# Side work of VectorE laid out by a table, the bias of the output projection moved into the residual, and constant matmuls in the opening

### Which function is being tuned?

```python
# x: (8, 2048, 1024) f32, one batch element per core; 16 heads of width 64, 8 experts
mod = (silu(c) @ wmod).reshape(8, 6, 1, -1)
sa, ca, ga, sb, cb, gb = (mod[:, i] for i in range(6))
ga, gb = (sign(g) * maximum(abs(g), 0.25) for g in (ga, gb))   # sign is +1 at 0
h = layernorm(x) * (1 + ca) + sa
Q, K, V = h @ wq + bq, h @ wk + bk, h @ wv + bv   # reshaped to (B*16, 2048, 64): 128 rows per head
attn = softmax(Q @ K.T / sqrt(64)) @ V
o = attn.reshape(B, S, E) @ wo + bo + h
x = x + ga * (layernorm(o) * gamma + beta)
h = layernorm(x) * (1 + cb) + sb
g = softmax(h @ gate_w + gate_b)                  # 8 experts
w = where(g >= 0.1, g, 0);  w = w / sum(w)
x = x + gb * sum_e w[:, e] * (h @ expert_w[e] + expert_b[e])
```

### What does the change do?

- VectorE's side work no longer stands at written steps. A list for each stage, with costs and a model of the steps' times, gives each piece the first step at which it fits ahead of the next eviction (side_steps); ScalarE's rstd and GpSimd's work follow that table. Centre and scale are separate pieces, the gate's arithmetic is in four.
- The layernorm of the new x (new_stat, new_centre, new_scale) of tiles 0 to 3 is deferred: it is read back from DRAM into xin in stages 11 to 13. h2 has two buffers.
- All evictions of K and V are VectorE's again (VALUES is empty).
- Units M 3, 4 and 5 move from stages 2, 3 and 14 to stages 4, 6 and 10. The gate unit takes 11 tiles in place of 12.
- The bias row is no longer a matmul of each O unit (tiles 1 to 15): two R units spread it over 128 partitions once, and a DMA that accumulates adds it to hb. GpSimd's addition of beta to xr becomes such a DMA as well.
- In the opening V (0, 2) comes ahead of V (0, 1), 5 and 6 matmuls of constants are put in, and SyncE's gamma, beta and xr loads wait for the last weight half, w_in0.

```diff
-GATED = 12
+GATED = 11
...
-        u += [("V", 0, 1), ("V", 0, 2), ("V", 0, 3), ("Q", 0, 2), ("Q", 0, 3)]
+        u += [("V", 0, 2), ("V", 0, 1), ("V", 0, 3), ("Q", 0, 2), ("Q", 0, 3)]
...
             if h == 2:
-                u += [("M", 3, 0), ("M", 3, 1)]
+                u = [("R", 0, 0), ("R", 0, 1)] + u
+            if h == 4:
+                u = [("M", 3, 0), ("M", 3, 1)] + u
+            if h == 6:
+                u = [("M", 4, 0), ("M", 4, 1)] + u
+            if h == 10:
+                u += [("M", 5, 0), ("M", 5, 1)]
         else:
             u += [("K", g, 2), ("K", g, 3)] + [("V", g, j) for j in range(4)]
-            if h == 3:
-                u += [("M", 4, 0), ("M", 4, 1)]
     if h == 14:
-        u += [("G", 0, 0), ("M", 5, 0), ("M", 5, 1), ("O", 13, 0), ("O", 13, 1)]
+        u += [("G", 0, 0), ("O", 13, 0), ("O", 13, 1)]
     if h in EARLY:
...
-SIZE = {"T": (8, 1), "C": (8, 1), "Q": (16, 2), "K": (16, 2), "V": (8, 2), "O": (9, 2), "B": (8, 2), "M": (1, 1),
-        "E": (8, 2), "G": (NFC * GATED, 2)}
+SIZE = {"T": (8, 1), "C": (8, 1), "Q": (16, 2), "K": (16, 2), "V": (8, 2), "O": (8, 2), "B": (8, 2), "M": (1, 1),
+        "R": (1, 1), "E": (8, 2), "G": (NFC * GATED, 2)}
 BLOCKS = STEPS // 2
+
+
+def size_of(u):
+    return 9 if u[:2] == ("O", 0) else SIZE[u[0]][0]
...
+DEFERRED = 4
+TURNS = list(range(DEFERRED, 10)) + [0, 1, 10, 2, 3, 11] + list(range(12, NT))
...
+COST = {"stat": 1.6, "pre_stat": 1.6, "new_stat": 1.6, "clamp": 2.2, "spread": 1.5,
+        "gate_max": 0.8, "gate_sum": 1.2, "gate_keep": 1.3, "gate_part": 1.3}
+EVICT = {"Q": 0.8, "K": 0.8, "C": 0.8, "T": 0.8, "M": 0.8, "R": 0.8, "B": 0.8, "V": 0.8, "O": 0.8,
+         "E": 0.9, "G": 0.5}
+
+
+LAG = {"centre": ("stat", 6), "pre_scale": ("pre_stat", 6), "new_scale": ("new_stat", 6),
+       "gate_sum": ("gate_max", 4)}
+SLACK = 0.3
+AFTER = {}
+
+
+VALUES = []
+
+
...
+def side_steps():
+
+
+    due = [0.0] * (NSTEP + 1)
+    for k in range(len(FIRST), len(ORDER)):
+        u = ORDER[k]
+        if u not in VALUES:
+            due[2 * ENDS[k] + 2] += 2.2 if u[:2] == ("M", 5) else EVICT[u[0]] + (1.0 if u[0] == "Q" and u[2] % 2 == 1 else 0.0)
+    for n in range(8, NSTEP, 8):
+        due[n] += 0.8
+    at, free = dict(HEAD0), 0.0
+    left = [(h, p) for h in range(NT) for p in SIDE[h]]
+    for n in range(NSTEP):
+        free = max(free, CLOCK[n]) + due[n]
+        nxt = next((m for m in range(n + 1, NSTEP) if due[m] > 0.0), NSTEP)
+        while left:
+            h, p = left[0]
+            soon = STEPS * h + (2 if p[0] == "pre_stat" else 0)
+            soon = max(soon, AFTER.get(p, 0))
+            if p[0] in LAG:
+                what, lag = LAG[p[0]]
+                lag += 2 if p[0] == "new_scale" and p[1] < DEFERRED else 0
+                soon = max(soon, at[what, p[1] | 1 if what == "stat" else p[1]] + lag)
+            if p[0] in ("clamp", "spread"):
+                soon = max(soon, 2 * ENDS[UNIT["M", 2, 1]] + 3)
...
+            cost = COST.get(p[0], 1.35)
+            if n < soon or free + cost > CLOCK[nxt] + SLACK:
+                break
+            at[p] = n
+            free += cost
+            left.pop(0)
+    assert not left, left
...
-VALUES = [u for u in ORDER if u[0] in "KV" and u[1] in (1, 2) or u in (("K", 3, 0), ("K", 3, 1))]
...
-        q.wait_ge(sem["w_in2"], 16)
+        q.wait_ge(sem["w_in0"], 16)
...
+    def new_again(q, t):
+
+        if t < 2:
+            q.wait_ge(sem["hb_done"], NT - 1 + t)
+        else:
+            q.wait_ge(sem["h2_done"], TURNS.index(t - 2) + 1)
         q.wait_ge(sem["xn_out%d" % (t % 2)], 16 * (t // 2 + 1))
-        if t + 2 < NT:
-            q.dma_start(xr[t % 2][:, :], x_h.ap()[128 * (t + 2):128 * (t + 3), :]
-                        ).then_inc(sem["xr_in%d" % (t % 2)], 16)
+        q.dma_start(xin[t % 2][:, :], xn_h.ap()[128 * t:128 * (t + 1), :]
+                    ).then_inc(sem["x_in%d" % (t % 2)], 16)
...
     def x_and_beta(q, t):
-        if t < NT - 1:
-            q.wait_ge(sem["exp_done"], STEPS * (t + 1) + 28)
+        if t == 0:
+            q.wait_ge(sem["gamga_done"], 1)
+        if 2 <= t < 12:
+            q.wait_ge(sem["exp_done"], STEPS * (t + 1) + 16)
         q.wait_ge(sem["xr_in%d" % (t % 2)], 16 * (t // 2 + 1))
-        q.tensor_tensor(xr[t % 2][:, :], xr[t % 2][:, :], BETGA[:, :], ALU.add
-                        ).then_inc(sem["xrb_done"])
+        q.dma_start(xr[t % 2][:, :], BETGA[:, :], accum_op=ALU.add
+                    ).then_inc(sem["xrb_in%d" % (t % 2)], 16)
+
+    def bias_row(q, t):
+
+        if t == 1:
+            q.wait_ge(sem["unit_free"], UNIT[("R", 0, 1)] + 1)
+            q.wait_ge(sem["unit_free"], UNIT[("T", 0, 1)] + 1)
+        if t in (2, 3):
+            q.wait_ge(sem["unit_free"], UNIT[("T", 1, 1)] + 1)
+        if t >= 4:
+            q.wait_ge(sem["hT_in"], 32 * (t // 2 - 1))
+        if t >= 2:
+            q.wait_ge(sem["exp_done"], min(STEPS * (t + 1) + 6, NSTEP))
+        q.dma_start(hb[t % 6][:, :], bob[:, :], accum_op=ALU.add
+                    ).then_inc(sem["hbo_in%d" % (t % 2)], 16)
...
-                q.matmul(out, cols(ctx[g % 2], fc, 128),
-                         W[3][:, DM * fc + 512 * j:DM * fc + 512 * (j + 1)],
-                         start=(fc == 0), stop=False)
+                mm = q.matmul(out, cols(ctx[g % 2], fc, 128),
+                              W[3][:, DM * fc + 512 * j:DM * fc + 512 * (j + 1)],
+                              start=(fc == 0), stop=(fc == NFC - 1 and g > 0))
+                if fc == NFC - 1 and g > 0:
+                    mm.then_inc(sem["unit_done"])
                 yield
-            q.matmul(out, sel[:, :], cols(borow, j, 512), start=False, stop=True
+            if g == 0:
+                q.matmul(out, sel[:, :], cols(borow, j, 512), start=False, stop=True
+                         ).then_inc(sem["unit_done"])
+                yield
+        if kind == "R":
...
+        awake(q, 5)
         for n in range(3):
             scores(q, n)
-        for _ in units(q, FIRST[RINGED:]):
+        for _ in units(q, FIRST[RINGED:-1]):
+            pass
+        awake(q, 6)
+        for _ in units(q, FIRST[-1:]):
             pass
...
+        if kind == "R":
+            q.tensor_copy(cols(bob, j, 512), ps).then_inc(sem["unit_free"])
...
+            if g > 0:
+                q.wait_ge(sem["hbo_in%d" % (g % 2)], 16 * ((g + 1) // 2))
...
+    def newest(t):
+        return xin[t % 2] if t < DEFERRED else xr[t % 2]
+
+    def new_stat(q, t):
+        if t < DEFERRED:
+            q.wait_ge(sem["x_in%d" % (t % 2)], 16 * (NT // 2 + t // 2 + 1))
+        q.drain()
+        moments(q, lane_of(t), newest(t)).then_inc(sem["ln3_stat"])
+
+    def new_centre(q, t):
+        centre(q, lane_of(t), newest(t)[:, :], CBb[:, :])
+
+    def new_scale(q, t):
+        k = TURNS.index(t)
+        q.wait_ge(sem["ln3_rstd"], k + 1)
...
+            for what, t in (p for p in AT if AT[p] == n):
+                if what == "sum":
+                    accumulate(q, t)
+                if what == "stat":
+                    ln1_stats(q, t // 2, t % 2)
```

More of the change, by code:

```diff
@@ L108, in pace @@
         for u, w in zip(some, wide):
-            n = SIZE[u[0]][0]
+            n = size_of(u)
             for k in range(w):
@@ L117, with step_times @@
 QUOTA, ENDS = pace()
-SUMS = ([(0, s) for s in (13, 15, 17, 27, 29, 31)] + [(1, s) for s in (4, 6, 26, 28, 30)]
-        + [(2, s) for s in (2, 7, 9, 11, 13, 18, 20, 22, 26, 28)] + [(3, s) for s in (7, 9, 13)]
-        + [(4, 17), (4, 24)] + [(h, 24) for h in range(5, 11)])
+UNIT_US = {"T": 0.44, "C": 0.44, "Q": 1.74, "K": 1.74, "V": 1.73, "O": 1.73, "B": 1.73, "M": 1.05,
+           "R": 0.22, "E": 1.73, "G": 2.5}
+def step_times():
+    blocks = [1.15] * BLOCKS * NT
+    for k in range(len(FIRST), len(ORDER)):
+        u = ORDER[k]
+        first = ENDS[k - 1] + 1 if k > len(FIRST) else 0
+        for m in range(first, ENDS[k] + 1):
+            blocks[m] += UNIT_US[u[0]] / (ENDS[k] + 1 - first)
+    clock = [0.0]
+    for n in range(NSTEP + 8):
+        clock.append(clock[-1] + max(1.95, blocks[min(n // 2, BLOCKS * NT - 1)]) / 2)
+    return clock
@@ new lines, with side_lists @@
+CLOCK = step_times()
+DEFERRED = 4
+TURNS = list(range(DEFERRED, 10)) + [0, 1, 10, 2, 3, 11] + list(range(12, NT))
+def side_lists():
+    side = {h: [] for h in range(NT)}
+    side[1] = [("stat", 4), ("stat", 5), ("centre", 4), ("scale", 4), ("clamp", 0), ("spread", 0),
+               ("centre", 5), ("scale", 5), ("clamp", 1), ("spread", 1), ("sum", 24), ("sum", 25)]
+    side[2] = [("pre_stat", 0), ("sum", 26), ("pre_centre", 0), ("pre_scale", 0), ("sum", 27),
+               ("sum", 28), ("stat", 6), ("stat", 7), ("sum", 29)]
+    side[3] = [("pre_stat", 1), ("sum", 30), ("pre_centre", 1), ("pre_scale", 1), ("centre", 6),
+               ("scale", 6), ("centre", 7), ("scale", 7), ("sum", 31), ("sum", 32)]
+    for h in range(4, NT):
+        t = h - 2
+        g = h // 2 + 2
```

(192 more changed lines are left out.)

132 lines of the change are left out of this document (65 added, 67 removed).

### What does the profiler show before the change?

How to read it: one execution, slowest core, us unless ns; L and a number is a source line. 1 busy time by engine, 2 the same in 40 slices (tenths; PEclk the granted TensorE clock), 3 DMA queues, 4 the chain that set the end, 5 groups by cost and what they waited for, 6 DMA issues and landing times.

```text
span 1082.2 us, 22466 instructions; the slowest of 8 cores (1078.1 to 1082.2 us)
## 1 busy us (share of the span) xinstructions
PE 1016.5 (94%) x9028; PEld 512.4 (47%) x9028; DVE 650.2 (60%) x830; ACT 522.1 (48%) x630; POOL 100.3 (9%) x138
## 2 busy tenths in 40 slices
PE   0769998999999999999998999999999999999998
PEld 0345645445555455655544444444444444444443
DVE  5536676666765667656446458435653334847976
ACT  1127977899999999999997960000000000000000
POOL 1200102101011110000121121011010100000000
PEclk9789999999999999999999999999999999999999
DMA  8996845453242522403266555555022222010033
GB/s 250 200 185 221 159 135 157 128 114 84 80 112 76 118 70 73 105 31 80 54 115 123 83 92 108 165 78 78 1 39 39 35 44 78 1 63 15 1 156 155
DMA packets 84232, 105.63 MB, mean 98 GB/s; under 512 B 51969, under 2 KB 58113, under 8 KB 84130
## 3 DMA queue, kind: packets, MB, share of 16 engines
q0 software_dynamic: 23312, 42.03, 21.1%
q1 hardware_dynamic: 57698, 62.15, 20.4%
q10 hardware_dynamic: 3120, 0.01, 0.2%
HBM read 101.90 MB, written 16.78 MB: 110 GB/s over the span
## 4 chain that ended last, share of the span: by engine, by line
PE 85%; DMA 6%; DVE 3%; DVEq 3%; issue 1%; ACT 1%; POOL 1%; ACTq 0%; SPq 0%; POOLq 0%
PE P L740 39%; PE P L680 12%; PE P L661 11%; PE P L587 9%; PE P L598 5%; PE P L619 5%; DMA wv_sb<-wv 4%; DMA mod<-wmod 2%; PE P L630 2%; ACT PT L515 1%; DVE mod L806 1%; DVEq L922 1%; PE P L623 1%; DVEq L905 1%; PE P L555 0%
## 5 line engine op out<-in xcount | busy, mean ns | idle before, releaser
L515 ACT ACTIVATE PT<-P 128x1024 bf16<-128x1024 f32 x512 | 492.1, 1025 | 66.1 <-PE P L663 56.8
L1123 DVE SCALAR_TENSOR_TENSOR facc<-P,wgate,facc 128x1024 bf16<-128x1024 f32 x88 | 113.0, 1284 | 139.2 <-PE P L740 137.9
L680 PEld LDWEIGHTS P<-Vt,PT 128*128 128x128 bf16 x4096 | 140.1, 98 | 116.6 <-issue 116.3
L680 PE MATMUL P<-Vt,PT 128*128 128x65 bf16 x4096 | 170.7, 195 | 7.3 <-DVE ct L906 6.6
L740 PE MATMUL P<-wv_sb,h2T 128*128 128x512 bf16 x512 | 112.1, 379 | 0.0
L740 PE MATMUL P<-wk_sb,h2T 128*128 128x512 bf16 x512 | 111.3, 379 | 0.0
L740 PE MATMUL P<-wo_sb,h2T 128*128 128x512 bf16 x512 | 110.8, 379 | 0.0
L740 PE MATMUL P<-wq_sb,h2T 128*128 128x512 bf16 x432 | 94.2, 379 | 0.0
L661 PE MATMUL P<-Qn,Kt 64*128 64x512 bf16 x256 | 82.8, 385 | 2.0 <-DVE Qx L877 1.9
L663 PE MATMUL P<-Qx,Kt 64*128 64x512 bf16 x256 | 82.9, 385 | 0.0
L661 PE MATMUL P<-Qx,Kt 64*128 64x512 bf16 x256 | 82.2, 381 | 0.6 <-ACT PT L515 0.6
(11 more groups left out here) (147 smaller groups left out, 911.3 us busy)
## 6 DMA issues: line engine op xcount, KB each, us to landing
mod<-wmod POOLq DMA_DIRECT2D x32, 512.0 KB, 4.9
xin<-x SPq DMA_DIRECT2D x16, 512.0 KB, 5.2
mod<-wmod SPq DMA_DIRECT2D x16, 512.0 KB, 10.0
xr<-x SPq DMA_DIRECT2D x16, 512.0 KB, 4.6
xnew<-xr SPq DMA_DIRECT2D x16, 512.0 KB, 2.6
wq_sb<-ew POOLq DMA_DIRECT2D x16, 256.0 KB, 6.2
wk_sb<-ew POOLq DMA_DIRECT2D x16, 256.0 KB, 6.0
wv_sb<-ew POOLq DMA_DIRECT2D x16, 256.0 KB, 6.2
```

The lines of the kernel that those rows point to most:

```text
L515: q.activation(PT[n % 4][:, :], S[n % 3][:, :], AF.Exp, bias=-3.0, scale=0.125).then_inc(sem["exp_done"])
L680: mm = q.matmul(pv3[:, b, :], cols(PT[n % 4], 4 * i + b, 128), v4[:, h % 4, 2 * p + i, :], start=(p == 0 and i == 0 and b == 0), stop=(p = ...
L1123: q.scalar_tensor_tensor(acc, ps[:, :], w, acc, ALU.mult, ALU.add).then_inc(sem["job_free"])
```

### How fast was the old version?

| | |
|---|---|
| median of 3 runs | 1085.61 us (1084.9 to 1103.58) |
| the profiled execution | 1083.71 us, span of its slowest core 1082.2 us |
| TensorE busy | 1016.5 us (94%) |
| VectorE busy | 650.2 us (60%) |
| ScalarE busy | 522.1 us (48%), 492.1 us of it the 512 exps |
| GpSimd busy | 100.3 us (9%) |
| chain that ended last | PE 85%, DMA 6%, DVE 3%, DVE's sequencer 3% |

### Faster or slower?

Change in run time: -0.88%.

The changed kernel takes 1075.71 us (median of 4 runs, 1074.59 to 1077.85) against 1085.77 us, a ratio of 0.9912 with a 95% interval of 0.9891 to 0.9933: 0.9% faster, where 2.1% was forecast. The time lies inside the stated range, near its slow end, but the gain is 10 us and not 23, so that of the three cases it is "within 2%", which had 0.42, and not "faster by over 2%", which had 0.54. In some executions, of the kernel before and of the experiments, the cores of one die ran at a lower clock and took longer (in one of the kernel before, at 0.946 to 0.969, 1105.99 us): the medians are over all executions, the ratios and their intervals over the undisturbed ones alone.

A forecast was written before the change was run, and what follows sets the result against it. It took the clean attention stages as bound by TensorE and ScalarE almost equally. Terms 10 + 5 + 2 - 3.5 + 4 + 4 = 21.5 us off, plus 1.5, made 23 us; it predicted 1062.5 us, range 1050 to 1077.

The forecast's parts named there:

- within 2%: Whole kernel: the case that its time stays within 2% of the kernel before, given a chance of 0.42.
- faster by over 2%: Whole kernel: the case that it gets over 2% faster than the kernel before, given a chance of 0.54.
- TensorE's waits behind crowded evictions in stages 2 to 5: Early stages: about 13 us lost as evictions stand behind VectorE's side work; moving it gives 10 us back.
- The bias matmuls: O units: bias matmuls of about 0.22 us, on the path in 26 units; dropping them saves 4 of 5.7 us.
- The clamp and the gate's arithmetic in stage 14: Stage 14, gate to first expert unit: 6.1 us lost to this VectorE work, 5 of them saved.
- M units in stages 4, 6 and 10: The moved units crowd these stages and free stage 3: nine squeezed units for five, 3.5 us back.
- the opening, stage 0 and stage 1: Start of the kernel: 4 us off for the opening and 2 us off for side work in stages 0 and 1.
- the later stages have room: Later stages: they can take the side work moved out of earlier ones, as VectorE is busy 60%; no cost given.
- almost equally: Attention stages: TensorE and ScalarE bind them about alike where they run clean, 32.7 us a stage.
- Stage 15 and the lesser load of ScalarE: Stage 15 and ScalarE's reduced work: 1.5 us off, added to the sum of the other terms.
- The rival: Stages 1 to 13: late K and V evictions and accumulating DMAs add 2.5 us each, about 1095 us; no separate chance.

### Why was the prediction wrong?

The main cause of the measured gain is that VectorE's side work in the early stages no longer stands ahead of the evictions. Stages 1 to 4 took 160.0 us before and 143.4 after (stages 2 and 3 alone 15 us less). With the same pieces put as early as they may go in stages 2 and 3, and nothing else changed, these two took 90.1 us in place of 66.5 and the whole kernel 1098.95 us in place of 1075.71. So the placing in gaps is needed for the gain: without it the two stages are longer than the 81.5 us of the kernel before, although VectorE has less to do in them.

How the gain divides between placing and less work was not measured. VectorE was busy 56.8 us of stages 2 and 3 before and 44.7 after, as the layernorms of the new x and some sums left them. The evictions of K and V taken off ScalarE are 3.9 of the 16.6 us of stages 1 to 4: with them put back the four stages took 147.3. Two pairs of M units left stages 2 and 3, for stages 4 and 6. They stay within stages 2 to 6, which took 182.0 us before and 168.5 after, so that 13.5 us of gain are left with the same M units in them.

A look at VectorE's timeline of the kernel before, in stage 3, shows how crowding cost time:

```profile
202.40 1.29 DVE L918 SCALAR_TENSOR_TENSOR u<-pre,mv,GAMGA 128x1024 f32<-128x1024 bf16 x1
207.32 1.29 DVE L923 SCALAR_TENSOR_TENSOR xr<-u,rstd,xr 128x1024 f32<-128x1024 f32 x1 [3.64 <-ACT rstd L467]
208.70 0.70 DVE L911 BATCH_NORM_STATS2 st<-xr 128x6 f32<-128x512 f32 x1
...
210.37 1.28 DVE L806 SCALAR_TENSOR_TENSOR mod<-mod,s_col,mod 128x1024 f32<-128x1024 f32 x1
```

and the chain of waits there, a little later, goes on so:

```profile
216.65 0.29 ACT lnv L464
...
218.03 0.60 ACT Vt L478
218.76 1.02 PE P L598 x4
```

VectorE stands 3.64 us for an rstd that ScalarE's order has behind its exps, and then has moments, sums and the moments of the next pair in a row. ScalarE in turn waits for the last of these moments ahead of its eviction of V, and TensorE's single shared bank is not free until then. The table puts six steps between moments and scale.

The prediction point by point:

- TensorE's waits behind crowded evictions in stages 2 to 5, forecast 10 us off: right in mechanism and too small. The four stages together gave 15.6 us, with five units squeezed into one block in them before and five after. The bias matmuls and the evictions taken off ScalarE are in that number.
- The clamp and the gate's arithmetic in stage 14, forecast 5 us off: right, the stage gave 6.8. With the clamps of M 5 put back into it the stage still took 35.4 us against 40.5 before, so the gate's split and placed arithmetic, one tile fewer in the gate and the rest of that stage's new order give 5.1, the clamps' leaving 1.7, each to about 1 us, which is what this stage scatters by.
- M units in stages 4, 6 and 10, which crowd them, forecast 3.5 us back: stages 6 and 10 grew by 2.0 and 3.5, and stage 4 did not grow. Stage 10 was the dearer: with its pair of M units put back into stage 14 it took 32.7 us and not 36.3. Two clamps' work goes with that pair of units; moving it out of stage 14 saved 1.7 us there and cost 3.6 here.
- **The step that failed most: the opening, stage 0 and stage 1, forecast 6 us off (4 for the opening, 2 for side work).** Stage 1 gave 1.6 us, but stage 0 ended 4.8 us later than before. No run shows the 4 us of the opening; the runs show 2.4 us in its place. A useful unit filled the wait for the second half of wv (2.99 us before, 0.88 now, on the slowest core of each), the granted clock was 1.00 from 76 to 84 us, and TensorE reached the transposes of the second pair of tiles 2.4 us sooner. This lead was lost at once. The diff also puts eight sums over rows of wmod into stage 0 in place of six; the fourth comes at step 21 and not 27, its row took 10.3 us from issue (92.11 us) to landing, and VectorE held the evictions of Q behind it. From those transposes to the end of stage 0 the changed kernel took 26.5 us and the kernel before 19.6. With six sums, at their old steps, this stretch took 19.6 us again, and the kernel 1071.53 us. SyncE's gamma, beta and x loads now cross these rows, but that is the smaller part: with the loads early again the stretch took 23.1 us, against 24.8 to 26.5 in five kernels with them late. The prediction gave the side work of stages 0 and 1 a gain, and did not ask whether the rows that it reads would be there.
- **A term that was missing: the deferral of four layernorms, with 5.3 us in stages 11 and 12.** The prediction said that the later stages have room, as VectorE is busy 60%, and gave the deferral no cost. It takes work out of stages 2 to 5, but the pieces come back with a DMA in front of each. With the read-back replaced by a tile already in SBUF, stage 11 took 33.0 us in place of 35.2 and stage 12, with 34.9, stayed inside its scatter of 34.6 to 35.6. So about 2 us are the read-back. The rest stays open: what stands there is VectorE's wait of 1.6 to 2.1 us for the transpose that frees an h2 buffer.
- The bias matmuls, forecast 4 us off: mis-sized. The clean stages 5, 7, 8, 9 and 13 together gave 0.8 us, though two matmuls less stand in each; at the prediction's 0.22 us for one that would be 2.2. The single matmul was priced about right: in stage 8 two of the exps of ScalarE started 1.29 us after the one before them, in the steps of the O units, and these became 1.08 to 1.12. What took the rest back was not tried. It is not that ScalarE was at its limit. Its rows in stage 8, first two exp groups (the first from the kernel before, right behind an rstd, the second from the changed kernel), then engine by engine the whole stage of the changed kernel:

```profile
397.66 3.75 ACT L515 ACTIVATE PT<-P 128x1024 bf16<-128x1024 f32 x4
...
376.21 16.07 ACT L709 ACTIVATE PT<-P 128x1024 bf16<-128x1024 f32 x16
...
359.70:392.10 32.40, 32.15 (x431) 19.44 (x431) 22.85 (x40) 31.18 (x36) 2.82 (x4) 1.00 0.70 163
```

An exp takes 1.02 us and overlaps the next. The four behind the rstd start about 0.91 us apart, as ScalarE catches up; the sixteen start 1.00 us apart, two to a block of 2.0 us. So ScalarE could go faster there, and TensorE, busy 32.15 of 32.40 us, is what these rows leave to set the pace. That the two bind "almost equally", as the prediction has it, is too strong.

- Stage 15 and the lesser load of ScalarE, forecast 1.5 us off: too small. Stage 15 gave 0.5, and the evictions off ScalarE 3.9, which are in the number of stages 1 to 4.
- The rival, that the accumulating DMAs and the K and V evictions on VectorE add a wait of 2.5 us to each stage: it did not happen. VectorE waited for the DMA of the bias row once, on three of the eight cores, by 1.0 us at most, and for that of beta never; with the evictions back on ScalarE the kernel was not faster.

The sum of the medians is then: stages 2 to 5 -15.6, 14 -6.8, 1 -1.6, 15 -0.5; 0 +4.8, 6 and 10 +5.5, 11 and 12 +5.3, and -0.2 for 7 to 9 and 13: -9.1, beside -8.3 at the end of stage 15 and -10 in the measured time of the slowest core. That the total came into the stated range owes something to luck: 5.6 us more than forecast in stages 2 to 5 stand against 9.2 us less in the opening and stages 0 and 1.

### What carries over to other kernels?

On an engine that goes through one written order, the place of a piece can cost many times its length: here sixteen pieces of VectorE that stood 2 to 20 steps earlier cost 23.6 us, with VectorE busy 45.15 us in place of 44.68. So look for each side piece at which eviction stands behind it, and at whether its own inputs (a DMA, another engine's small step) are there by then. A schedule that knows only durations has to be checked for landing times: every piece moved earlier needs its DMA's issue-to-landing time, under the traffic of that moment, in front of it (here 10.3 us for a row of wmod in stage 0). And a saved matmul is to be followed up in the stages that it left: here the exps of its steps in stage 8 started 1.08 to 1.12 us apart and not 1.29, and the stages as a whole kept less than half of that.

### What did the runs show of the hardware?

One stall of TensorE, of 3.91 us, cost an estimated 6.5 us, as the granted clock fell to 0.50 in it. The timeline of PE of the changed kernel at the start of stage 12, behind the read-back, and then the granted clock of three stretches (the third number from the end of each line):

```profile
498.79 1.04 PE L882 MATMUL P<-Vt,PT 128*128 128x65 bf16 x16 [3.91 <-DVE ct L1110]
499.64 1.90 PE L781 MATMUL P<-hT,wq_sb 128*128 128x256 bf16 x8
...
505.44 0.66 PE L882 MATMUL P<-Vt,PT 128*128 128x65 bf16 x16
505.94 1.04 PE L781 MATMUL P<-hT,wq_sb 128*128 128x256 bf16 x8
```

```profile
496.00:497.00 1.00, 0.00 (x0) 0.00 (x0) 0.83 (x3) 0.29 (x1) 0.00 (x0) 1.00 1.08 165
...
498.00:499.00 1.00, 0.21 (x5) 0.24 (x6) 0.93 (x3) 0.00 (x0) 0.00 (x0) 0.50 0.53 140
...
505.00:507.00 2.00, 2.00 (x30) 1.30 (x30) 1.83 (x2) 1.61 (x2) 0.00 (x0) 1.00 0.72 131
```

TensorE stood idle for 3.91 us. The clock was 1.00 at first, 0.50 by the end of the stall, and 1.00 again from 505 us. Between, 16 value matmuls took 1.04 us where they take 0.66 at 1.00, and 8 projection matmuls 1.90 where they take 1.04. The two blocks from 498.79 to 505.44 us took 6.65 us, where two clean blocks take about 4.0, so that the stall cost an estimated 2.6 us on top of its 3.9.

In the opening the granted clock was 1.00 from 76 to 84 us on all eight cores of the changed kernel (before, 1.00 on one and 0.64 to 0.93 on seven), with the useful unit V (0, 2) in the wait for the second half of wv. The constants don't stand in that wait: their bursts of 5 and 6 matmuls start at 56.15 to 59.49 and at 65.16 to 69.26 us, ahead of V (0, 0). On four cores a wait of 2.04 to 2.80 us came behind one of the bursts all the same, and the clock went to 0.50. What the constants or the unit do to the clock alone was not tried.
